# Gathered places and voltages in two sets, and the small chain moved into one block

**Trace summary.** How to read it: one execution, slowest core, us unless ns; L and a number is a source line. 1 busy time by engine, 2 the same in 40 slices (tenths; PEclk the granted TensorE clock), 3 DMA queues, 4 the chain that set the end, 5 groups by cost and what they waited for, 6 DMA issues and landing times.

```text
span 247.7 us, 3630 instructions
## 1 busy us (share of the span) xinstructions
PE 145.5 (59%) x1128; PEld 95.8 (39%) x1128; DVE 199.8 (81%) x484; ACT 135.8 (55%) x209; POOL 124.9 (50%) x123
## 2 busy tenths in 40 slices
PE   3678595805452258557593047825888478899300
PEld 2458594605331145344221035314475155236100
DVE  1878999979999898899799999999996695722820
ACT  3891776593979285955709378929734151122000
POOL 7257545545463545655354726373627199910520
PEclk9996575995598557958659558995558979999955
DMA  5995646454547648404546304032222976640394
GB/s 146 364 290 202 188 157 185 171 169 172 170 172 249 167 179 226 188 22 170 172 171 189 151 0 174 36 135 85 89 86 96 369 328 239 255 169 3 140 378 166
DMA packets 20311, 43.45 MB, mean 175 GB/s; under 512 B 3192, under 2 KB 5440, under 8 KB 19776
## 3 DMA queue, kind: packets, MB, share of 16 engines
q1 hardware_dynamic: 18240, 43.15, 49.7%
q0 software_dynamic: 2048, 0.04, 0.6%
HBM read 17.99 MB, written 25.18 MB: 174 GB/s over the span
## 4 chain that ended last, share of the span: by engine, by line
DVE 27%; issue 24%; DMA 13%; POOL 11%; ACT 10%; PE 8%; POOLq 1%; DVEq 0%; SPq 0%; ACTq 0%
DVE arena L807 11%; POOL xn L543 10%; ACT arena L624 7%; DMA out_dram<-arena 5%; DVE xT L920 5%; DMA picks<-out_dram,picks 5%; PE pbk L247 3%; DVE arena L813 3%; DMA rstar<-in_x_dram,goods 2%; DVE arena L824 2%; DVE nvlt L871 2%; PE pAP L258 2%; ACT arena L608 1%; DMA xn<-in_x_dram 1%; DVE vpre L877 1%
## 5 line engine op out<-in xcount | busy, mean ns | idle before, releaser
L558 POOL DMA_INDIRECT rstar<-in_x_dram,goods x32 | 50.5, 1579 | 58.5 <-DVE goods L836 37.9
L624 ACT ACTIVATE arena<-arena 128x2056 uint8<-128x2056 f32 x24 | 46.0, 1919 | 31.5 <-DVE arena L910 30.1
L807 DVE TENSOR_TENSOR_SCAN arena<-arena,vend 128x1025 f32<-128x1025 f32 x24 | 56.4, 2351 | 4.1 <-issue 2.7
L566 POOL DMA_INDIRECT picks<-out_dram,picks x32 | 41.7, 1303 | 16.0 <-issue 8.3
L247 PE MATMUL pbk<-ident,xT 128*128 128x128 f32 x192 | 38.9, 357 | 11.5 <-ACT wvT L593 6.5
L247 PEld LDWEIGHTS pbk<-ident,xT 128*128 128x128 f32 x192 | 30.1, 186 | 19.3 <-ACT wvT L593 6.7
L608 ACT ACTIVATE arena<-pin 128x1024 f32<-128x1024 f32 x32 | 33.5, 1046 | 5.7 <-PE pin L247 5.7
L543 POOL TENSOR_TENSOR xn<-xn,arena 128x512 f32<-128x512 f32 x21 | 25.6, 1254 | 20.0 <-ACT arena L694 14.2
L247 PE MATMUL pin<-ident,xn 128*128 128x128 f32 x128 | 25.6, 355 | 13.4 <-ACT xT L615 10.5
L247 PEld LDWEIGHTS pin<-ident,xn 128*128 128x128 f32 x128 | 19.6, 183 | 21.2 <-issue 12.7
L258 PE MATMUL pAP<-xT,U 128*32 128x128 f32 x256 | 14.3, 395 | 17.3 <-DVE xT L920 14.4
(11 more groups left out here) (142 smaller groups left out, 194.4 us busy)
## 6 DMA issues: line engine op xcount, KB each, us to landing
out_dram<-arena SPq DMA_DIRECT2D x32, 512.5 KB, 3.8
xn<-in_x_dram SPq DMA_DIRECT2D x7, 1024.0 KB, 7.4
arena<-in_mask_SxS_bk_dram SPq DMA_DIRECT2D x4, 1024.0 KB, 8.2
out_dram<-xn SPq DMA_DIRECT2D x4, 1024.0 KB, 4.3
out_dram<-xn SPq DMA_DIRECT2D x7, 512.0 KB, 4.9
xn<-in_x_dram SPq DMA_DIRECT2D x4, 256.0 KB, 3.9
xT<-in_L_cond_Wt_dram SPq DMA_DIRECT2D x1, 1024.0 KB, 10.5
xT<-in_L_cond_Wq_dram SPq DMA_DIRECT2D x1, 1024.0 KB, 7.5
```

The source lines that it names most:

```text
L558: nc.gpsimd.indirect_dma_start(xstar[:, u:u + 1], None, x_flat, bass.IndirectOffsetOnAxis(ap=place[:, u:u + 1], axis=0), element_offset=ch ...
L566: nc.gpsimd.indirect_dma_start(vprev[:, u % PAIR:u % PAIR + 1], None, out_flat[0:path_start(u) + P * PROW, :], bass.IndirectOffsetOnAxis(a ...
L624: nc.scalar.activation(spilt, rest_of(u).unsqueeze(2).to_broadcast([P, CHUNK + 2, SUB]), ACT.Copy, accum_out=vend[:, u // G, u % G:u % G + ...
L807: nc.vector.tensor_tensor_scan(path[:, u % 2, 1:PATH], scan_of(u), scan_of(u), begin, ALU.add, ALU.add).then_inc(s_path, 1)
```

**Old kernel.**

| | before |
|---|---|
| time, median of 3 runs | 251.79 us (250.0 to 259.96) |
| profiled execution, time | 249.46 us |
| profiled execution, span | 247.7 us |
| VectorE busy | 199.8 us (81%) |
| PE / ScalarE / GpSimd busy | 59% / 55% / 50% |
| chain that ended last: VectorE / issue / DMA / GpSimd | 27% / 24% / 13% / 11% |
| scans, line 807, 32 | 75.2 us busy (56.4 + 18.8) |
| gathers of inputs, line 558, and voltages, line 566, 32 each | 50.5 and 41.7 us busy on GpSimd |

**Reference program.**

```python
rates = jax.nn.relu(inputs) * DT          # DT = 0.001
def step(voltage, rate_t):
    spikes = voltage
    for _ in range(T_SUBSTEPS):           # 4
        voltage = voltage + rate_t
        spikes = jnp.floor(voltage)
        voltage = voltage - spikes
    return (voltage, spikes)
...
x = x + spiking(x, cond)                  # spikes / DT
x = x + attention(x, cond, mask, Wq, Wk, Wv, Wt, Wo)
```

**Patch.** The gathered voltages and their addresses (`vprev`, `vplace`) are held for four units and not for two, so that one half's gathers can be asked for while the last half's voltages are still unread; the semaphores on which gathers are counted (`s_got`, `s_vgot`) become two each, one for even and one for odd halves. In each half from the second on, `rate_there` and `first_add` move from between the scans and counts to behind the first mark, and the rest of the chain moves from between places and marks to behind the second mark, in one block. `mx` and `nmx` become two columns of one tensor. Every operation keeps its size and its number of executions.

```diff
-        picks = sb("picks", [P, 2 * PAIR + 1])
-        vprev = picks[:, 0:PAIR]
-        vplace = picks[:, PAIR:2 * PAIR].bitcast(u32)
-        vbase = picks[:, 2 * PAIR:2 * PAIR + 1]
+        picks = sb("picks", [P, 4 * PAIR + 1])
+        vprev = picks[:, 0:2 * PAIR]
+        vplace = picks[:, 2 * PAIR:4 * PAIR].bitcast(u32)
+        vbase = picks[:, 4 * PAIR:4 * PAIR + 1]
...
-        s_vgot = sem("s_vgot")
+        s_vgot = [sem(f"s_vgot{i}") for i in range(2)]
...
-        s_got = sem("s_got")
+        s_got = [sem(f"s_got{i}") for i in range(2)]
...
                     if u >= PATHS:
-                        sp.wait_ge(s_vgot, 16 * PAIR * ((u - PATHS) // PAIR + 1))
+                        h = (u - PATHS) // PAIR
+                        sp.wait_ge(s_vgot[h % 2], 16 * PAIR * (h // 2 + 1))
...
-                        vprev[:, u % PAIR:u % PAIR + 1], None, out_flat[0:path_start(u) + P * PROW, :],
-                        bass.IndirectOffsetOnAxis(ap=vplace[:, u % PAIR:u % PAIR + 1], axis=0),
-                        element_offset=path_start(u), bounds_check=P * PROW - 1, oob_is_err=False).then_inc(s_vgot, 16)
+                        vprev[:, u % G:u % G + 1], None, out_flat[0:path_start(u) + P * PROW, :],
+                        bass.IndirectOffsetOnAxis(ap=vplace[:, u % G:u % G + 1], axis=0),
+                        element_offset=path_start(u), bounds_check=P * PROW - 1, oob_is_err=False).then_inc(s_vgot[u // PAIR % 2], 16)
...
                     scan_path(u)
                     count(u)
-                    if h:
-                        rate_there(h - 1)
                     find_place(u)
                     scan_path(u + 1)
-                    if h:
-                        first_add(h - 1)
                     count(u + 1)
-                    if h:
-                        wrap(h - 1, 0)
                     find_place(u + 1)
-                    if h:
-                        next_add(h - 1, 0)
                     find_voltage(h)
                     mark_step(u)
                     if h:
-                        wrap(h - 1, 1)
-                        next_add(h - 1, 1)
+                        rate_there(h - 1)
+                        first_add(h - 1)
                     mark_step(u + 1)
                     if h:
-                        wrap(h - 1, 2)
-                        next_add(h - 1, 2)
-                    if h:
-                        wrap(h - 1, 3)
+                        for i in range(SUB - 1):
+                            wrap(h - 1, i)
+                            next_add(h - 1, i)
+                        wrap(h - 1, SUB - 1)
                         spike_height(h - 1)
                         start_bits(h - 1)
                         start_top(h - 1)
```

More of the change, by code:

```diff
@@ L99, in spiking_residual_attention @@
         pT = sb("pT", [P, TPC, P])
-        mx = sb("mx", [P, 1])
-        nmx = sb("nmx", [P, 1])
+        maxima = sb("maxima", [P, 2])
+        mx = maxima[:, 0:1]
+        nmx = maxima[:, 1:2]
         mrow = rows[0:1, P:P + SLAB]
@@ L559, in fetch @@
                         xstar[:, u:u + 1], None, x_flat, bass.IndirectOffsetOnAxis(ap=place[:, u:u + 1], axis=0),
-                        element_offset=chunk_start(u), bounds_check=CHUNK * D - 1, oob_is_err=False).then_inc(s_got, 16)
+                        element_offset=chunk_start(u), bounds_check=CHUNK * D - 1, oob_is_err=False).then_inc(s_got[u // PAIR % 2], 16)
                 def fetch_voltage(u):
@@ L841, in find_voltage @@
                     dve.wait_ge(s_cnt, PAIR * (h + 1))
-                    nc.vector.tensor_scalar(vplace[:, :], cnt[:, h // HALVES % 2, columns(h)], -2.0, vbase[:, :],
+                    nc.vector.tensor_scalar(vplace[:, columns(h)], cnt[:, h // HALVES % 2, columns(h)], -2.0, vbase[:, :],
                                             ALU.mult, ALU.add).then_inc(s_vplace, 1)
                 def rate_there(h):
-                    dve.wait_ge(s_got, 16 * PAIR * (h + 1))
+                    dve.wait_ge(s_got[h % 2], 16 * PAIR * (h // 2 + 1))
                     nc.vector.tensor_scalar(rstar_of(h), xstar[:, PAIR * h:PAIR * h + PAIR], 0.0, DT, ALU.max,
@@ L856, in first_add @@
                     dve.wait_ge(s_rs, h + 1)
-                    dve.wait_ge(s_vgot, 16 * PAIR * (h + 1))
+                    dve.wait_ge(s_vgot[h % 2], 16 * PAIR * (h // 2 + 1))
                     if h:
@@ L860, in first_add @@
                         dve.wait_ge(s_spk, h)
-                    nc.vector.tensor_tensor(vpre[:, :], vprev[:, :], rstar_of(h), ALU.add).then_inc(s_chain, 1)
+                    nc.vector.tensor_tensor(vpre[:, :], vprev[:, columns(h)], rstar_of(h), ALU.add).then_inc(s_chain, 1)
                 def rstar_of(h):
```

**Effect.** Run time went up by 3.2%.

The kernel got slower. The ratio of its time to that of the kernel before is 1.0316, with a 95% interval of 1.0243 to 1.0389. Its median is 258.75 us (256.99 to 260.42, 6 runs), that of the kernel before 254.62 us (250.0 to 260.0, 6 runs, among them the three of the first table). The kernel before has disturbed runs among its six; the ratio leaves them out, so it is larger than the quotient of the medians.

A forecast was written before the change was run, and what follows sets the result against it. VectorE, 81% busy, was taken as the limit: 10.2 us of chain cost less 2.5 of waits gave +7.7, taken as +6.5 because other short waits absorb some. Forecast 258.3 us, range 252.5 to 261.5.

The forecast's parts named there:

- The cost of a half: From second accumulator read to late rates, a half was to take 2.99 us, 0.73 more than before.
- the 1.46 us that the chain takes alone: The block from first add to spike height, each link waiting for the one before: 1.46 us, about 0.2 a link.
- give back nothing there: Taking the first add and the rate out of the scans' and counts' gaps saves nothing, as those gaps are latency.
- Fourteen halves that pay: Fourteen halves each pay the longer chain, 10.2 us together; the last doesn't, as it runs into the last wait.
- other short waits take some of it back: Part of the +7.7 us falls into VectorE's short waits for ScalarE's carried voltages, so +6.5 was taken.
- The waits for gathers going away: VectorE's waits of 1.6 us for voltages and 0.9 for inputs go, both being asked for over 1 us later.
- The last wait: VectorE's wait for the last voltages, 3.98 us, behind the last half: only shortened, it stays.
- The sum: Over the whole kernel, 10.2 us of cost less 2.5 of waits is +7.7, taken as +6.5.
- The way to the other side: Gathers and stores limit halves; two sets free scans of waits: not slower, about 250.5 us. Chances: within 2% 0.30, faster 0.07.

**Why the prediction was right in its cost and wrong in its gain.**

The main cause is the one forecast. The kernel works through 16 halves, counted from 0, and in each it runs the chain of the half before. This chain of small operations, each needing the last one's result, used to lie in gaps that VectorE had anyway, and as one block it waits for itself. The same block with links that don't need each other's results took the kernel from a ratio of 1.0316 to 1.0045, and the piece of a half that holds it from 2.98 to 2.23 us, where the kernel before has 2.26. A second cause was not forecast: a wait for gathered voltages in the second half (h = 1) that grew from 0.56 to 4.12 us.

- **The cost of a half** was forecast as 2.99 us in place of 2.26 from the second accumulator read to the late rates, worked out from the 1.46 us that the chain takes alone. Measured: 2.98. With only the links in the block, and the rate (`rate_there`) and the first add in their old gaps, it was 2.76. This step held, and so did the step that the rate and the first add, taken out from beside the scans and counts, give back nothing there.
- **Fourteen halves that pay**, 10.2 us together: the stretch is 0.71 to 0.83 us longer in each of the fourteen, the waits in it left out, 10.4 us together. This held. So did the guess that other short waits take some of it back, 1.2 us in the forecast: half 3 gets back 0.7 us, and half 9 0.4 us, of which the trace shows 0.2 as a wait.
- **The waits for gathers going away** is the step that failed: 1.6 us for voltages and 0.9 us for inputs were to go, -2.5 us. In halves 7 and 8 they did go, 1.4 us. But in the second half 1.13 us of waits became 4.12 us, +3.0 in place of -1.1, and the waits for gathers as a whole rose from 6.5 to 7.3 us. The forecast took the data's arrival as fixed and asked only how much later VectorE would ask for it.
- **What the runs showed in its place:** the rate's wait for its inputs had held the second scan back until GpSimd had begun to build its second voltage gather, 0.34 us ahead of the scan, and that build took 1.00 us. With the rate moved behind the scan this wait was gone: the scan started first, the build took 2.92 us, and the data came at about 27.5 us and not at 23.4. Two runs show it from both sides: with the rate of that half alone put back, the build took 1.00 us and the wait was gone; with the rate alone made late in the old order, the build took 2.92 us, the wait was 5.25 us, and the ratio rose from 1.0035 to 1.0197.
- **What stays open:** of the 4.1 us by which the data came later, the build's end explains 1.7 (22.81 against 21.12 us). The other 2.4 lie between the end of the build and the data's use, 4.7 us against 2.3, and their cause stays open: with the 1 MB load that is issued at that time put off, it was still 4.1 us. The 0.5 MB store issued just ahead of the build's end is a candidate that no run tested.
- **The last wait**, 3.98 us, was to be shortened only: it is 3.21.
- **The sum** was +6.5 us on 251.79 us, 2.6%; measured are 3.16% by the ratio, which is 7.9 us on 250, and 9.4 us between the profiled spans. Half by half, the forecast's 6.5 and the 4.1 that it missed in the second half make 10.6, against 10.3 added up from the profiles. That the median of 258.75 us is close to the 258.3 forecast is partly luck: the ratio applied to 251.79 gives 259.7 us, and applied to the median of all six runs of the kernel before, 254.62 us, it gives 262.7 us, above the range. The way was right, and the size was too small by the stall in the second half.
- **The sizes of the two causes** are known to about 1% only. The links free of each other give back 2.7%, and the rate made late costs 1.6%; together that is more than the 2.8% between the kernel after and the one that has the two sets but the old order.
- **The way to the other side**, that two sets of gathers free the scans, is answered by the kernel with the sets and the old order: 1.0035 (0.9972 to 1.0098).

The Trainium skill, in "VectorE: DVE Perf Modes", section "Rules for kernel authors", says of chained VectorE operations to minimize the count of operations, not of semaphores. In this kernel the count of both was kept and 0.72 us a half was lost by the order alone; 0.20 us for a link that needs the last result against 0.07 us for the same operation without that need. By the measurement, what stands between dependent operations counts too.

**What to carry to other kernels.**

A chain of small dependent operations should be spread over the gaps that larger operations on the same engine leave; gather it into a block only if something is gained that is worth about 0.20 - 0.07 = 0.13 us for each link. Such a loss showed here as busy time (199.8 us before, 206.2 after) and under no engine's name as a wait: compare distances from start to start, in the engine's timeline, with those of neighbours that are independent. And before a wait is taken away, look at which other engine does its work during it: what starts earlier can collide with that work, and an early collision (here in the second half) can cost more than the wait.

**What the runs showed of the hardware.**

In these traces GpSimd's build of an indirect DMA takes 1.0 to 1.5 us where no VectorE scan was running as it began, and is held by a scan (fp32 inputs in SBUF) that was. In the kernel after, all fourteen builds that started inside a scan ended 0.8 to 1.0 us after the scan's end, whenever they had started: at 17.14 us for 2.44 us under the scan of 16.43 to 18.78, and at 19.89 us for 2.92 us under that of 19.65 to 22.00. A build that began first was not held: in the kernel before, one began at 20.12 us, 0.34 us ahead of a scan, and took 1.00 us; another, at 179.54 us, began 0.03 us into a scan and took 1.00 us too. The Trainium skill, in "SBUF — State Buffer", section "Who interferes with whom", states that a VectorE instruction with two SBUF inputs contends with a GpSimd instruction that reads SBUF; the scans have two such inputs, and the traces agree with it. The trace doesn't show the port itself.

A load brought forward or put off by one half is not neutral either: one 1 MB load issued about 16 us later (38.74 against 22.40 us) cost some 3.6% more (1.0686 / 1.0316), by a single wait of 10.7 us of VectorE for a product of TensorE, which had waited for the chunk.
